# A gate moved forward and its mix moved from GpSimd to VectorE in the last stretch of a four-layer kernel

## The edit

The gate of group 6 runs one to two steps sooner, and ScalarE's copies of group 6 and its high halves are put in other steps to go with it. The mix of group 6 is eight VectorE operations (shared part in step 6, expert part in step 7) instead of ten GpSimd ones. In every gate the copy of the logits and the "1 + tanh" operation are folded into their users (12 counted steps become 10). In the last products TensorE does the logits before, and the first down product of the second half after, the third-last piece; VectorE does group 7's maximum before the low half of step 9 and the normalising before the low half of step 11.

```diff
-GATE_STEPS = 12
+GATE_STEPS = 10
...
-            pool.wait_ge(gate_dve, GATE_STEPS * NPAIR)
-            pool.wait_ge(o_done, 2 * GB * (NPAIR - 1))
-            for j in range(GB):
-                pool.tensor_scalar(z[:, 0, j, :], ssb[:, LAST_RING, j, :], gw[:, 1, j:j + 1], None, ALU.mult) \
-                    .then_inc(z6_done, 1)
-                pool.tensor_scalar(last_e[:, 0, j, :], esb[:, LAST_RING, j, :], gw[:, 0, j:j + 1], None, ALU.mult) \
-                    .then_inc(z6_done, 1)
...
-            pool.tensor_tensor(z[:, 0, :, :], z[:, 0, :, :], xT[:, b:b + GT].rearrange("p (j n) -> p j n", j=GB), ALU.add) \
-                .then_inc(z6_done, 1)
...
-            pool.tensor_tensor(osb[:, 0, :, :], z[:, 0, :, :], last_e[:, 0, :, :], ALU.add).then_inc(o6_done, 1)
...
                     if k == 1:
                         expert_out(LAST - 1)
-                    if k in (2, 4, 6):
-                        half_hi(k - 1, 0, k // 2 - 1)
+                        shared_out(LAST - 1)
                     if k == 2:
-                        shared_out(LAST - 1)
-                    if k == 6:
+                        half_hi(1, 0, 0)
+                    if k in (3, 5, 7):
+                        half_hi(k, 0, k // 2)
+                    if k == 3:
                         gate_tanh(NPAIR - 1, 0, GB)
-                    if k == 10:
-                        gate_tanh(NPAIR, GB, 2 * GB)
-                    if k == 7:
-                        half_hi(k, 0, 3)
                     if k >= 8:
                         half_hi(k, 1, k - 8)
+                    if k == 9:
+                        gate_tanh(NPAIR, GB, 2 * GB)
...
-                ve.tensor_copy(glog[:, :, n0:n1],
-                               psX[1][:, 16:16 + 4 * GB].rearrange("p (a b) -> p a b", a=2)[:, :, n0:n1]) \
+                logits = psX[1][:, 16:16 + 4 * GB].rearrange("p (a b) -> p a b", a=2)[:, :, n0:n1]
+                ve.tensor_reduce(gmax[:, n0:n1], logits.rearrange("p a b -> p b a"), mybir.AxisListType.X, ALU.max) \
                     .then_inc(gate_dve, 1)
...
-                ve.tensor_scalar(gnum[:, :, n0:n1], gtanh[:, :, n0:n1], 1.0, None, ALU.add).then_inc(gate_dve, 1)
...
-                    ve.tensor_tensor(gexp[:, a, n0:n1], gnum[:, a, n0:n1], gden[:, 1 - a, n0:n1], ALU.mult) \
+                    ve.scalar_tensor_tensor(out=gexp[:, a, n0:n1], in0=gtanh[:, a, n0:n1], scalar=1.0,
+                                            in1=gden[:, 1 - a, n0:n1], op0=ALU.add, op1=ALU.mult) \
...
+            def mix6_shared(j):
+                b = B - 2 * GB + j
+                ve.scalar_tensor_tensor(out=part[:, 0, j, :], in0=ssb[:, LAST_RING, j, :], scalar=gw[:, 1, j:j + 1],
+                                        in1=xT[:, b * P:(b + 1) * P], op0=ALU.mult, op1=ALU.add).then_inc(z_done, 1)
+
+            def mix6_expert(j):
+                ve.wait_ge(z_done, 2 * GB * (NPAIR - 1) + j + 1)
+                if j == 0:
+                    ve.wait_ge(out_sem[0], 16 * (NPAIR - 1))
+                ve.scalar_tensor_tensor(out=osb[:, 0, j, :], in0=esb[:, LAST_RING, j, :], scalar=gw[:, 0, j:j + 1],
+                                        in1=part[:, 0, j, :], op0=ALU.mult, op1=ALU.add).then_inc(o_done, 1)
...
-                    if k in (2, 4, 6):
-                        half_lo(k - 1, 0, k // 2 - 1)
+                        group_columns(LAST - 1)
                     if k == 2:
-                        group_columns(LAST - 1)
+                        half_lo(1, 0, 0)
+                        gate_relu(q, 0, GB)
                         mix_expert(p, 0)
                     if k == 3:
-                        gate_relu(q, 0, GB)
+                        gate_max(q, 0, GB)
+                        mix_expert(p, 1)
                     if k == 4:
-                        mix_expert(p, 1)
-                    if k == 5:
-                        gate_max(q, 0, GB)
+                        half_lo(3, 0, 1)
+                        gate_weights(q, 0, GB)
                     if k == 6:
-                        gate_weights(q, 0, GB)
+                        half_lo(5, 0, 2)
+                        for j in range(GB):
+                            mix6_shared(j)
                     if k == 7:
-                        half_lo(k, 0, 3)
+                        mix6_expert(0)
+                        mix6_expert(1)
+                        half_lo(7, 0, 3)
+                        mix6_expert(2)
+                        mix6_expert(3)
                         last_columns()
                     if k == 8:
                         gate_relu(NPAIR, GB, 2 * GB)
-                    if k == 10:
-                        gate_ratio(NPAIR, GB, 2 * GB)
-                    if k == 11:
-                        gate_exp(NPAIR, GB, 2 * GB)
-                    if k >= 8:
-                        half_lo(k, 1, k - 8)
+                        half_lo(8, 1, 0)
                     if k == 9:
                         gate_max(NPAIR, GB, 2 * GB)
-                gate_norm(NPAIR, GB, 2 * GB)
+                        half_lo(9, 1, 1)
+                    if k == 10:
+                        gate_exp(NPAIR, GB, 2 * GB)
+                        half_lo(10, 1, 2)
+                    if k == 11:
+                        gate_norm(NPAIR, GB, 2 * GB)
+                        half_lo(11, 1, 3)
...
+                    if k == 2:
+                        gate_hidden(NPAIR - 1, 0, GB)
                     if k == 3:
-                        gate_hidden(NPAIR - 1, 0, GB)
-                    if k == 4:
                         gate_logits(NPAIR - 1, 0, GB)
...
                 half_in(9, 1)
-                half_down(1, 0)
                 gate_logits(NPAIR, GB, 2 * GB)
                 half_in(10, 1)
+                half_down(1, 0)
+                half_in(11, 1)
                 half_down(1, 1)
-                half_in(11, 1)
```

More of the change, by code:

```diff
@@ L118, in build_kernel @@
         ghid = sb("ghid", [P, 2 * GB])
-        glog = sb("glog", [P, 2, 2 * GB])
         gmax = sb("gmax", [P, 2 * GB])
@@ L122, in build_kernel @@
         gtanh = sb("gtanh", [P, 2, 2 * GB])
-        gnum = sb("gnum", [P, 2, 2 * GB])
         gden = sb("gden", [P, 2, 2 * GB])
@@ L191, in build_kernel @@
         z_done, o_done = sem("z_done"), sem("o_done")
-        z6_done, o6_done = sem("z6_done"), sem("o6_done")
         TL0 = ROUNDS * TILES
@@ L284, in _ @@
             finish_pair(NPAIR - 2)
-            sp.wait_ge(o6_done, 1)
+            sp.wait_ge(o_done, 2 * GB * (NPAIR - 1) + GB)
             sp.dma_start(out[:, B - 2 * GB:B - GB, :], osb[:, 0, :, :]).then_inc(out_sem[0], 16)
             for i in range(2):
-                sp.wait_ge(o_done, 2 * GB * (NPAIR - 1) + i + 1)
+                sp.wait_ge(o_done, 2 * GB * (NPAIR - 1) + GB + i + 1)
                 b0 = B - GB + 2 * i
@@ L323, in _ @@
                     expert_columns(bass.ds(8 * p + s, 1), s // GB, s % GB, 8 * p + (s - 7))
-            pool.wait_ge(gate_dve, GATE_STEPS * NPAIR)
-            pool.wait_ge(o_done, 2 * GB * (NPAIR - 1))
-            for j in range(GB):
-                pool.tensor_scalar(z[:, 0, j, :], ssb[:, LAST_RING, j, :], gw[:, 1, j:j + 1], None, ALU.mult) \
-                    .then_inc(z6_done, 1)
-                pool.tensor_scalar(last_e[:, 0, j, :], esb[:, LAST_RING, j, :], gw[:, 0, j:j + 1], None, ALU.mult) \
-                    .then_inc(z6_done, 1)
-            b = (LAST - 1) * GT
-            pool.wait_ge(z6_done, 2 * GB)
-            pool.tensor_tensor(z[:, 0, :, :], z[:, 0, :, :], xT[:, b:b + GT].rearrange("p (j n) -> p j n", j=GB), ALU.add) \
-                .then_inc(z6_done, 1)
-            pool.wait_ge(out_sem[0], 16 * (NPAIR - 1))
-            pool.wait_ge(z6_done, 2 * GB + 1)
-            pool.tensor_tensor(osb[:, 0, :, :], z[:, 0, :, :], last_e[:, 0, :, :], ALU.add).then_inc(o6_done, 1)
         @block.scalar
@@ L461, in gate_tanh @@
             def gate_tanh(q, n0=0, n1=2 * GB):
-                sc.wait_ge(gate_dve, GATE_STEPS * q + 6)
+                sc.wait_ge(gate_dve, GATE_STEPS * q + 5)
                 sc.activation(gtanh[:, :, n0:n1], gdiff[:, :, n0:n1], ACT.Tanh, scale=0.5).then_inc(gate_act, 1)
@@ L701, in gate_max, with gate_exp @@
                 ve.wait_ge(gate_pe, 2 * q + 2)
-                ve.tensor_copy(glog[:, :, n0:n1],
-                               psX[1][:, 16:16 + 4 * GB].rearrange("p (a b) -> p a b", a=2)[:, :, n0:n1]) \
+                logits = psX[1][:, 16:16 + 4 * GB].rearrange("p (a b) -> p a b", a=2)[:, :, n0:n1]
+                ve.tensor_reduce(gmax[:, n0:n1], logits.rearrange("p a b -> p b a"), mybir.AxisListType.X, ALU.max) \
                     .then_inc(gate_dve, 1)
                 ve.wait_ge(gate_dve, GATE_STEPS * q + 4)
[L706 to L709, removed]
+                ve.tensor_tensor(gdiff[:, :, n0:n1], logits, gmax[:, n0:n1].unsqueeze(1).to_broadcast([P, 2, n1 - n0]),
                                  ALU.subtract).then_inc(gate_dve, 1)
```

(18 more changed lines are left out.)

## The program it belongs to

```python
def _L3(hidden_states, type_label, Wi0, Wi1, Wo, sWi0, sWi1, sWo, g0, g1):
    def _gated_ffn(x, wi0, wi1, wo):
        return jax.nn.gelu(x @ wi0, approximate=True) * (x @ wi1) @ wo
    share_out = _gated_ffn(hidden_states, sWi0, sWi1, sWo)
    # the expert of each batch: Wi0[type_label] and so on, the same FFN
    expert_out = jnp.einsum('bsf,bfd->bsd', hg * hl, Wo[type_label])
    gate_in = jnp.concatenate([expert_out[:, 0], share_out[:, 0]], axis=-1)
    weights = jax.nn.softmax(jax.nn.relu(gate_in @ g0) @ g1, axis=-1)
    return expert_out * w0 + share_out * w1      # w0, w1: the two weights of a batch
# x = x + L0(x); x = x + L1(x); x = x + L2(x); x = x + L3(x)
```

## Baseline

| what | value |
|---|---|
| median of three runs | 822.92 us (822.11 to 823.24) |
| the profiled execution, and its span | 821.37 us, 819.4 us |
| TensorE / VectorE / ScalarE / GpSimd busy | 809.4 / 584.3 / 440.5 / 23.8 us |
| granted TensorE clock, mean | 0.999 |
| gate weights of group 6 on VectorE (six operations) | from 802.72 to 803.91 us |
| last low half on VectorE ends, last output piece made | 814.2 us, 817.2 us |

### One profiled run, no edit

The page is one execution under the profiler, slowest core; times in us unless marked ns, Lnnn a source line. Parts: engine busy times, 40 slices in busy tenths (PEclk is TensorE's granted clock), DMA queues, the critical chain, the costliest instruction groups (busy, mean ns, idle before and its releaser), DMA issues. The chain is left out here.

```text
span 819.4 us, 14156 instructions
## 1 busy us (share of the span) xinstructions
PE 809.4 (99%) x4158; PEld 690.0 (84%) x4158; DVE 584.3 (71%) x1218; ACT 440.5 (54%) x793; POOL 23.8 (3%) x57
## 2 busy tenths in 40 slices
PE   9999999999999999999999999999999999999996
PEld 7888888888888888888888888888899999999995
DVE  7987777777877787778777777778834444555566
ACT  6665555555555555565556555555664334444433
POOL 0200000000000000000000000000011000000003
PEclk9999999999999999999999999999999999999999
DMA  8000001001001001000000200000401144454631
GB/s 308 1 4 36 0 1 40 1 0 41 0 0 38 1 0 39 2 1 12 27 0 0 66 0 0 0 0 1 152 9 35 36 147 162 155 183 164 203 131 39
DMA packets 15329, 41.82 MB, mean 51 GB/s; under 512 B 2642, under 2 KB 7586, under 8 KB 15138
## 3 DMA queue, kind: packets, MB, share of 16 engines
q1 hardware_dynamic: 15122, 40.91, 14.7%
q10 hardware_dynamic: 144, 0.26, 0.1%
HBM read 39.07 MB, written 2.10 MB: 50 GB/s over the span
## 5 line engine op out<-in xcount | busy, mean ns | idle before, releaser
L361 ACT ACTIVATE act<-psG 128x512 f32<-128x512 f32 x288 | 172.2, 598 | 242.4 <-PE psG L915 242.1
L579 DVE TENSOR_TENSOR hid<-act,psU 128x512 f32<-128x512 f32 x288 | 197.9, 687 | 122.1 <-ACT act L361 115.1
L532 DVE TENSOR_TENSOR rbuf<-hid,rbuf 128x512 fp32r<-128x512 f32 x288 | 197.1, 685 | 0.0
L367 ACT ACTIVATE rbuf<-hid 128x512 fp32r<-128x512 f32 x288 | 179.8, 624 | 3.1 <-DVE hid L579 2.6
L913 PE MATMUL psY<-rbuf 128*128 128x512 f32 x288 | 112.0, 389 | 0.0
L914 PE MATMUL psY<-rbuf 128*128 128x512 f32 x288 | 112.0, 389 | 0.0
L915 PE MATMUL psY<-rbuf 128*128 128x512 f32 x288 | 112.0, 389 | 0.0
L913 PE MATMUL psG<-xhi,rbuf 128*128 128x512 f32 x287 | 111.9, 390 | 0.1
L915 PE MATMUL psG<-xlo,rbuf 128*128 128x512 f32 x287 | 111.7, 389 | 0.0
L914 PE MATMUL psG<-xhi,rbuf 128*128 128x512 f32 x287 | 111.7, 389 | 0.0
L915 PE MATMUL psU<-xlo,rbuf 128*128 128x512 f32 x287 | 111.7, 389 | 0.0
(11 more groups left out here) (143 smaller groups left out, 927.9 us busy)
## 6 DMA issues: line engine op xcount, KB each, us to landing
raw<-in_w SPq DMA_DIRECT2D x16, 768.0 KB, 4.4
ebuf<-in_w SPq DMA_DIRECT2D x16, 768.0 KB, 4.4
raw<-in_wsets SPq DMA_DIRECT2D x9, 768.0 KB, 4.3
wcat<-in_W SPq DMA_DIRECT2D x32, 64.0 KB, 1.8
xT<-in_xt SPq DMA_DIRECT2D x7, 256.0 KB, 5.0
out_x<-h SPq DMA_DIRECT2D x7, 256.0 KB, 5.5
exT<-in_ex_t SPq DMA_DIRECT2D x1, 1024.0 KB, 9.9
raw<-in_wsets SPq DMA_DIRECT2D x2, 256.0 KB, 3.7
```

Source lines behind the costliest of these rows:

```text
L361: sc.activation(act[:, c % 2, :], psG[c % 2][:, :], ACT.Silu).then_inc(silu_done, 1)
L367: sc.activation(ring((s - 1) // FC % 2, k, 0), hid[:, k, :], ACT.Copy).then_inc(hi_done, 1)
L532: ve.tensor_tensor(dst, value, hi.bitcast(F32), ALU.subtract).then_inc(done, 1)
L579: ve.tensor_tensor(hid[:, c, :], act[:, c % 2, :], psU[c % 2][:, :], ALU.mult).then_inc(mul_done, 1)
```

## On the chip

The edit hardly moved the run time (-0.4%).

The changed kernel took 819.04 us (median of 6 runs, 818.75 to 820.09); the kernel before took 822.79 us in the same measurement (6 runs, 821.69 to 823.24). The ratio is 0.996, with a 95% interval of 0.995 to 0.9971: faster by 0.3% to 0.5%. The profiled execution took 818.94 us with a span of 817.0 us, against 821.37 and 819.4 us before.

A forecast was written before the change was run, and what follows sets the result against it. In the last 30 us it took the end to be set by a cycle through ScalarE, VectorE and TensorE, not TensorE alone. 822.9 less 1.85 us of GpSimd hold-up, other terms cancelling, gave 821.1 us, range 820.0 to 822.2.

The forecast's parts named there:

- The two GpSimd additions hold up VectorE by 0.94 + 0.91 = 1.85 us: Last group's tail: whole-group GpSimd additions lengthen one low half by 0.94 us and one maximum by 0.91 us; removing them recovers 1.85 us.
- the chain: From the last group's seventh product: the dependent ScalarE, VectorE and TensorE operations that end last, said to contain all 1.85 us.
- hold each other up: At the two overlaps in the tail: GpSimd and VectorE were read as delaying one another, 1.85 us in all.
- What the new order brings and costs cancels to within 0.3 us: Last products and last gate: earlier gelu, tanh ahead of it, folded gate operations and moved normalising balance to within 0.3 us.
- The eight mix operations cost nothing: Tail on VectorE: four replace group 6's gate weights, two fit ScalarE's 0.42 us high half with about 0.1 us overrun, two run under TensorE.
- about the same length: Group 6's gate weights, 802.72 to 803.91 us: the first four mix operations take their place, four taking 1.13 us.
- The sum starts from a median of 822.9 us: Whole kernel: the forecast subtracted 1.85 us from 822.9 us, giving 821.1 us.
- a ring: From the last group's seventh product, this cycle sets the end: ScalarE's gelu, VectorE's product, ScalarE's high half, VectorE's low half, TensorE.

## Looking back

### Why the prediction was wrong in its size

The direction and the main cause were right; the measured 819.04 us lies below the forecast range of 820.0 to 822.2 us. The main cause of the gain is that GpSimd no longer holds up VectorE: with GpSimd's mix left out of the old kernel and nothing else changed, the low half of step 9 took 0.42 us instead of 1.36 and the maximum 0.17 us instead of 1.07, and the stretch from step 6's product to the last VectorE operation fell by 1.64 us, out of 2.52 us for the whole change.

The forecast was a gain of 1.85 us and the medians moved by 3.75 us. Of the 1.9 us between them, the order of the last steps accounts for 0.74, the place of the mix for 0.17, the hold-up for 0.21 the other way, and the start of the kernel, by inference, for 1.2.

- **The two GpSimd additions hold up VectorE by 0.94 + 0.91 = 1.85 us, all in the chain: right in mechanism, 0.21 us too much.** Once the hold-up was gone, the product of step 10 waited for its gelu instead (VectorE idle 0.21 us). The stretch gained 1.64 us, of which some 0.06 us came from a low half that had stood beside one of GpSimd's multiplications. That it is the additions was shown a second time: put back on GpSimd in the changed kernel, where they start earlier, they stretched another low half from 0.42 to 1.18 us. The two engines do not hold each other up, as the prediction has it: the additions took 1.28 to 1.30 us beside a held-up VectorE operation and 1.29 us where they met none.
- **What the new order brings and costs cancels to within 0.3 us: this is the step that failed.** It was sized as a gelu of step 10 (the prediction's "third-last piece") less than 0.5 us sooner, minus 0.2 us of tanh. With the whole old order of the last products and the last gate put back into the changed kernel the stretch was 0.74 us longer (lowest run 0.86 us), and with TensorE's old order alone 0.80 us. The gelu of step 10 starts 0.87 us after the product of step 9 in the changed kernel, the tanh ahead of it included, and 1.60 us after it with the old order. In the old order TensorE first does a down product, and waits 0.35 us for its low half. In the old trace this did not show, as VectorE, held up, could begin the product of step 10 only at 811.64 us, while its gelu had ended at 810.02 us: a second limit lay behind the first one.
- **The eight mix operations cost nothing, since the first four stand where the gate weights stood: right.** From the product of step 6 to that of step 7 it took 2.17 us before and 2.00 us after, 0.17 us better than "about the same length". The four expert operations did not delay the end: the low half of step 7 came 0.89 us after the product of step 7, 0.90 us before. With the mix put back on GpSimd in the changed kernel it took 1.61 us from product to product, so the mix fills 0.39 us of the chain that the sooner gate had freed, and costs nothing against the gate weights that it displaced.
- **The sum starts from a median of 822.9 us as if all executions began alike: this was left out, and by inference it carried the time out of the range.** 1.64 + 0.74 + 0.17 = 2.55 us agree with the traces' 2.52 and the lowest runs' 2.56 us, and 822.9 less 2.5 us is 820.4 us, still inside the range; but the medians of the measurement are 3.75 us apart. Of the six runs of the kernel before four took 822.74 us or more, of the changed kernel five took 819.11 us or less. Eight executions of the kernels here were traced: the four that took 1.1 us or more over their kernel's lowest run all began with some ten matmuls at half pace (0.43 us apart instead of 0.23 us), and the four others did not. That the measurement happened to draw more such starts for the kernel before would explain the remaining 1.2 us; this is luck of the draw, and inferred, as no such execution of that kernel or of the changed one was traced. That the change itself makes them rare is not borne out: of 34 runs of the four variants of the changed kernel 15 lay 1 us or more over the lowest of their own kernel, of 54 further runs of the kernel before 25.

The trace of GpSimd and VectorE can be set beside the Trainium skill, page "SBUF — State Buffer": by the section "Who interferes with whom" a VectorE instruction with two inputs in SBUF contends with a GpSimd instruction that reads SBUF, and by the section "Summary: rules for kernel authors" the second to issue waits until the first is through. The traces agree for the additions: the low half and the maximum, both with two SBUF inputs and both issued second, took 1.36 and 1.07 us and ended 0.27 and 0.01 us after the recorded ends of the additions, while a product with one input in PSUM under such an addition kept 0.42 us. They do not agree for GpSimd's eight multiplications by a scalar, which also read SBUF: low halves issued after them took 0.43 and 0.48 us. Where a low half had started first, with the mix put back on GpSimd in the changed kernel, the multiplication took 0.73 and 0.77 us instead of 0.60. A low half issued after a multiplication, in the old kernel:

```profile
807.50 0.60 POOL L328 TENSOR_SCALAR w<-w,gw 128x128 f32<-128x128 f32 x1
...
807.66 0.48 DVE L532 TENSOR_TENSOR xlo<-hid,xhi 128x256 fp32r<-128x256 f32 x1 [0.41 <-ACT xhi L492]
```

### What to carry to other kernels

An operation on an "idle" engine is not free when it makes operations of an engine in the chain take three to over six times as long, as GpSimd's additions did here (1.36 us for 0.42, 1.07 us for 0.16): look in the timeline for one line with two durations, and for what lies over the long one. When a hold-up is removed from a ring, ask which engine would have come last without it, and size that too; here the order of the last steps was worth 0.74 us that the old trace hid. For differences of 0.2% to 0.5%, compare the stretch that the change touches in both traces before trusting medians, and look at how the runs behind a median are spread before taking it as the base of a sum.

### What the runs showed of the hardware

The start varied: in some executions the first 128x512 matmuls of the layers took 0.63 us and stood 0.43 us apart, until about 9 to 10 us of the span, in others 0.39 to 0.50 us, mostly 0.23 us apart. The timeline of an execution with the half-pace start (the old kernel without GpSimd's mix), and the answer by windows on it (busy us and count of TensorE, weight loads, VectorE, ScalarE, GpSimd; then clock, DMA share, GB/s):

```profile
6.13 0.63 PE L927 MATMUL psG<-xlo,rbuf 128*128 128x512 f32 x1
6.55 0.63 PE L923 MATMUL psU<-xhi,rbuf 128*128 128x512 f32 x1
...
6.00:7.00 1.00, 1.00 (x4) 0.73 (x4) 1.00 (x2) 0.84 (x2) 0.00 (x0) 1.00 0.96 308
```

The same stretch of the changed kernel:

```profile
6.14 0.40 PE L932 MATMUL psU<-xhi,rbuf 128*128 128x512 f32 x1
6.38 0.39 PE L934 MATMUL psU<-xhi,rbuf 128*128 128x512 f32 x1
```

The clock column says 1.00 in both, so it does not tell them apart; what slows the start stays open. The cost can be seen at step 6: its product starts at 803.59 us with the half-pace start and at 801.78 us in the first trace of the old kernel, where everything between is the same work. Not all of the 1.8 us need be the start's, as a second trace of the old kernel, without the half-pace start, has this product at 802.34 us.

At the other end, the last three matmuls of that second execution met a granted clock of 0.50, the lower of TensorE's two levels (1.2 of 2.4 GHz), while TensorE waited for low halves, 1.34 us and then 0.62 us. Its last operations came 0.4 us later for it. In the first trace TensorE waited equally long and the clock stayed at 1.00, so the waits alone do not decide it.
